# Scan tiles of 4 states x 32 channel rows with B and C spread through DRAM, and four of 32 drives on GpSimd

### What does this kernel compute?

```python
x = x + mixer(layernorm(x)); x = x + ffn(layernorm(x))

# mixer: 8 heads, 32 inner channels per head, 16 states per channel
xin, z = split(einsum('blhd,hde->blhe', xh, W_in))
xc = silu(conv_b + causal_conv_of_4_taps(xin, conv_w))
dtr, Bm, Cm = split(einsum('blhd,hde->blhe', xc, W_xp))     # 1 + 16 + 16
dt = softplus(einsum('blhr,hrd->blhd', dtr, W_dt) + b_dt)
A = -exp(A_log)
h_t = exp(dt_t * A) * h_(t-1) + dt_t * B_t * xc_t            # over 1024 tokens
y_t = sum over states of h_t * C_t
out = einsum((y + Dp * xc) * silu(z), W_out)

# ffn: 8 experts, 128 -> 256 -> 128
gates = softmax over the top 2 of (x @ Wr + br), 0 elsewhere
out = sum over e of gates_e * (relu(x @ W1_e + b1_e) @ W2_e + b2_e)
```

### Which lines change?

A tile now holds 4 states of 32 rows instead of 16 states of 8 rows. Four tiles (the four quarters of the states) use the same 32 rows of dt and of dt*xc, so a set of rows is fetched once for four tiles, into one of six places, repeated over the states by the DMA; one copy is written to DRAM instead of five. B and C differ between the four quarters: both are copied from PSUM to SBUF, written to DRAM four times and fetched as four tiles each per chunk. The decay goes to a ring of its own of six places, the drive to a ring of four places in SBUF, and four of a chunk's 32 drives (tiles 5, 13, 21, 29) are made on POOL. The three PSUM banks of the drives are gone: the experts have two banks for the hidden layer and two for the output in every chunk, and the router has one of its own. The projections alternate between both `ps_ab` banks. All slot tables are set anew.

```diff
-AHEAD = 8
-DRB = 3
+SETS = 6
+DEC = 6
+DRV = 4
+POOL_DRIVES = (5, 13, 21, 29)
...
-        cmat = sb("cmat", [P, 2, TOK])
-        rows = sb("rows", [P, 2, AHEAD, TOK])
-        spread = nc.dram_tensor("spread", [2, 2, NT, COPIES, P, TOK], F32, kind="Internal").ap()
+        rows = sb("rows", [P, 2, SETS, TOK])
+        decay = sb("decay", [P, DEC, TOK])
+        drive = sb("drive", [P, DRV, TOK])
+        bc_own = sb("bc_own", [P, 2, TOK])
+        bc = sb("bc", [P, 2, NQ, TOK])
+        spread = nc.dram_tensor("spread", [2, 2, NT, P, TOK], F32, kind="Internal").ap()
+        bc_all = nc.dram_tensor("bc_all", [2, 2, NQ * H, NS, NS, TOK], F32, kind="Internal").ap()
...
+            def spread_bc(c, w, par):
+
+                sp.wait_ge(s_bc[w], c + 1)
+                nonneg(sp, s_pr if w else s_h, DI * (c - 1))
+                for k in range(NS):
+                    sp.dma_start(bc_all[par, w, :, k, :, :], bc_own[:, w, :]).then_inc(s_bw[w], 16)
+
+            def fetch_set(c, T, R, par):
+
+                n = 2 * NS * c + NS * T + R
+                old = n - SETS
+                for w, used in ((0, s_de), (1, s_h)):
+                    sp.wait_ge(s_wr[w][T], 16 * (c + 1))
+                    if old >= 0:
+                        sp.wait_ge(used, DI * (old // (2 * NS)) + DT * (old % (2 * NS) // NS) + DT - NS + old % NS + 1)
+                    source = spread[par, w, T, 32 * R:32 * R + 32, :].unsqueeze(1).to_broadcast([32, NS, TOK])
+                    sp.dma_start(rows[:, w, n % SETS, :], source).then_inc(s_ld[w][n % SETS], 16)
+
+            def fetch_bc(c, w, S, par):
+
+                sp.wait_ge(s_bw[w], 16 * NS * (c + 1))
+                if c > 0:
+                    sp.wait_ge(s_pr if w else s_h, DI * (c - 1) + DT + NS * S + NS)
+                source = bc_all[par, w, H * S:H * S + H, :, :, :].rearrange("h l m t -> (h l m) t")
+                sp.dma_start(bc[:, w, S, :], source).then_inc(s_bl[w][S], 16)
...
-                pool.tensor_tensor(prod[:, n_mod(i), :], state[:, n_mod(i), :], cmat[:, par, :],
+                S = tile_of(i)[1]
+                if i < DT and i % NS == 0:
+                    pool.wait_ge(s_bl[1][S], 16 * (c + 1))
+                pool.tensor_tensor(prod[:, n_mod(i), :], state[:, n_mod(i), :], bc[:, 1, S, :],
                                    ALU.mult).then_inc(s_pr, 1)
+
+            def drives(c, i):
...
+                nonneg(pool, s_h, n - DRV + 1)
+                pool.tensor_tensor(drive[:, n % DRV, :], rows[:, 1, place, :], bc[:, 0, S, :],
+                                   ALU.mult).then_inc(s_dp, 1)
...
                     if cb is not None:
                         product(cb, i, bpar)
+                        if i + DRV - 1 in POOL_DRIVES:
+                            drives(cb, i + DRV - 1)
...
-                act.activation(rows[:, 0, i % AHEAD, :], rows[:, 0, i % AHEAD, :], ACT.Exp,
-                               scale=neg_a[:, d:d + 1]).then_inc(s_de, 1)
+                act.wait_ge(s_ld[0][place], count)
+                nonneg(act, s_h, n - DEC + 1)
+                act.activation(decay[:, n % DEC, :], rows[:, 0, place, :], ACT.Exp,
+                               scale=neg_a[:, i:i + 1]).then_inc(s_de, 1)
...
             def drives(c, i, par):
 
+                if i in POOL_DRIVES:
+                    return
...
-                nonneg(dve, s_h, n - DRB + 1 + (i < 2))
-                dve.tensor_tensor(ps_dr[i % DRB][:, :], rows[:, 1, i % AHEAD, :], ps_ab[par][:, :],
+                nonneg(dve, s_h, n - DRV + 1)
+                dve.tensor_tensor(drive[:, n % DRV, :], rows[:, 1, place, :], bc[:, 0, S, :],
                                   ALU.mult).then_inc(s_dr, 1)
...
-                dve.tensor_tensor_scan(state[:, n_mod(i), :], rows[:, 0, i % AHEAD, :], ps_dr[i % DRB][:, :],
+                dve.tensor_tensor_scan(state[:, n_mod(i), :], decay[:, n % DEC, :], drive[:, n % DRV, :],
                                        initial, ALU.mult, ALU.add).then_inc(s_h, 1)
```

More of the change, by code:

```diff
@@ L84 @@
[L84 to L94, removed]
+PE_AT = dict(turn=1, in0=4, in1=5, in2=5, in3=6, dtr=14, dt0=14, dt1=15, c=17, b=20, y=4, out=5, turn2=9,
+             route=13)
@@ new lines @@
+ACT_AT = dict(norm=0, xnT=1, cv0=4, cv1=8, silu=11, dtr=11, sp00=12, sp01=13, sp02=14, sp10=17, sp11=17,
+              sp12=18, c=18, b=21, norm2=10, turn2=11, expo=15)
+DVE_AT = dict(stat0=0, stat1=1, stat2=2, dt0=34, dt1=42, gate0=43, gate1=10, x2=15, cstat0=15, cstat1=16,
+              cstat2=16)
+POOL_AT = dict(rstd=0, mul0=17, mul1=20, rstd2=6)
+SP_AT = dict(xt=3, store=13, residual=10, spread00=14, spread10=17, spread01=26, spread11=20, bc0=25, bc1=16)
+SET0_AT = [20, 27, 31, 31]
+SET1_AT = [8, 9, 12, 12]
@@ new lines @@
+B_AT = [28, 33, 37, 40]
+C_AT = [30, 37, 43, 44]
+ROUTE_AT = [25, 26, 27, 28, 30, 31, 31, 32, 32, 33, 34, 35, 36, 36, 37, 38, 38]
+HIDDEN_AT = [13, 13, 17, 17, 17, 17, 18, 19, 22, 23, 23, 24, 28, 31, 31, 31]
+RELU_AT = [12, 12, 15, 15, 16, 18, 21, 23, 24, 26, 28, 30, 30, 30, 31, 31]
+EXPERT_AT = [16, 16, 17, 18, 19, 19, 23, 23, 28, 28, 31, 31, 32, 33, 33, 33]
+SCALE_AT = [19, 19, 23, 27, 30, 30, 35, 35]
+ADD_AT = [20, 25, 26, 28, 34, 34, 46, 47]
+HIDDEN_LAST = [12, 16, 16, 16, 17, 17, 18, 18, 18, 18, 18, 21, 28, 28, 30, 31]
@@ L96 @@
+RELU_LAST = [14, 14, 14, 14, 15, 15, 19, 19, 21, 23, 30, 32, 35, 38, 40, 40]
+EXPERT_LAST = [16, 17, 18, 18, 18, 18, 18, 18, 25, 25, 30, 31, 32, 39, 40, 40]
+SCALE_LAST = [19, 19, 20, 25, 32, 41, 44, 44]
+ADD_LAST = [18, 20, 21, 31, 31, 41, 48, 50]
 Y_AT = 6
 K_ID, K_YSEL = 0, 128
-K_HM1 = K_YSEL + NQ * 32
+K_HM1 = K_YSEL + 32
 K_HM2 = K_HM1 + H
@@ L105 @@
 K_HMX = K_HM3 + H
-K_TURN = K_HMX + H
-K_END = K_TURN + P
-COPIES = 5
+K_END = K_HMX + H
 C_CB = 0
@@ L114, with tile_of @@
 C_END = C_WO + NT * DH
-def channel(i):
+def tile_of(i):
     return i // DT, i % DT // NS, i % NS
@@ L204, in build @@
         acc = sb("acc", [P, TT, P])
-        ps_dr = [ctx.enter_context(nc.psum_tensor(f"ps_dr{i}", [P, TOK], F32)) for i in range(DRB)]
         ps_ab = [ctx.enter_context(nc.psum_tensor(f"ps_ab{i}", [P, TOK], F32)) for i in range(2)]
         ps_y = ctx.enter_context(nc.psum_tensor("ps_y", [P, TOK], F32))
-        ps_c = [ctx.enter_context(nc.psum_tensor(f"ps_c{i}", [P, TOK], F32)) for i in range(2)]
-        r_lg, r_eq, r_lg2 = (ps_c[1][:, TT * E * k:TT * E * (k + 1)].rearrange("p (t e) -> p t e", t=TT)
+        ps_h = [ctx.enter_context(nc.psum_tensor(f"ps_h{i}", [P, TOK], F32)) for i in range(2)]
+        ps_o = [ctx.enter_context(nc.psum_tensor(f"ps_o{i}", [P, TOK], F32)) for i in range(2)]
+        ps_r = ctx.enter_context(nc.psum_tensor("ps_r", [P, TOK], F32))
+        r_lg, r_eq, r_lg2 = (ps_r[:, TT * E * k:TT * E * (k + 1)].rearrange("p (t e) -> p t e", t=TT)
                              for k in range(3))
         ident = cst[:, K_ID:K_ID + P]
-        ysel = cst[:, K_YSEL:K_YSEL + NQ * 32].rearrange("p (q m) -> p q m", q=NQ)
+        ysel = cst[:, K_YSEL:K_YSEL + 32]
         head_of_in = cst[:, K_HM1:K_HM1 + H]
-        head_of_ch = cst[:, K_HM2:K_HM2 + H]
         head_of_x = cst[:, K_HMX:K_HMX + H]
-        turn = cst[:, K_TURN:K_TURN + P]
         order = cst[:, K_ORD:K_ORD + TT * E].rearrange("p (t e) -> p t e", t=TT)
@@ L241, in build @@
         s_xc = sem("xc_silu")
-        s_b = sem("b_ready")
-        s_c = sem("c_ready")
+        s_bc = [sem("b_ready"), sem("c_ready")]
+        s_bw = [sem("b_written"), sem("c_written")]
+        s_bl = [[sem(f"{name}_loaded_{S}") for S in range(NQ)] for name in ("b", "c")]
         s_spa = sem("softplus_act")
@@ L247, in build @@
         s_wr = [[sem(f"spread_{w}{T}") for T in range(NT)] for w in range(2)]
-        s_ld = [[sem(f"{name}_rows_{r}") for r in range(AHEAD)] for name in ("dt", "dx")]
+        s_ld = [[sem(f"{name}_rows_{r}") for r in range(SETS)] for name in ("dt", "dx")]
         s_de = sem("decay_ready")
         s_dr = sem("drive_ready")
+        s_dp = sem("drive_of_pool_ready")
         s_h = sem("state_ready")
@@ L313, in steps, with set_of @@
             step(None, None, None, n_chunks - 1, 0)
-        def fetched(c, i):
-            return 16 * (DI // AHEAD * c + i // AHEAD + 1)
+        def set_of(c, i):
+            T, S, R = tile_of(i)
+            n = 2 * NS * c + NS * T + R
+            return n % SETS, 16 * (n // SETS + 1)
         def nonneg(eng, s, value):
@@ L349, in spread_out @@
                     nonneg(sp, s_h, DI * (c - 1))
[L350 to L369, removed]
+                sp.dma_start(spread[par, w, T, :, :], val[:, w, T, :]).then_inc(s_wr[w][T], 16)
+            def spread_bc(c, w, par):
[4 more added lines that the diff above has]
+            def fetch_set(c, T, R, par):
+                n = 2 * NS * c + NS * T + R
+                old = n - SETS
[11 more added lines that the diff above has]
+                sp.dma_start(bc[:, w, S, :], source).then_inc(s_bl[w][S], 16)
             def opening():
@@ L376, in opening @@
```

(156 more changed lines are left out.)

126 lines of the change are left out of this document (50 added, 76 removed).

### Where does the old version spend its time?

One profiled execution on the slowest core, in us unless ns is written; L12 is line 12 of the kernel. 1 busy time (PEld: TensorE's weight loads), 2 busy tenths in 40 slices (PEclk: granted clock), 3 DMA queues, 4 the chain that ended last, 5 costly groups with the idle time before them and its releaser, 6 DMA issues. The chain is left out here.

```text
span 669.0 us, 8684 instructions
## 1 busy us (share of the span) xinstructions
PE 544.7 (81%) x2448; PEld 275.4 (41%) x2448; DVE 537.5 (80%) x890; ACT 435.6 (65%) x867; POOL 438.7 (66%) x402
## 2 busy tenths in 40 slices
PE   4708562789998989988999799898999895898696
PEld 1203110334552555444543455344635453355364
DVE  4248799999989978999999978998899889884300
ACT  2424842497679856796789566976788575483254
POOL 0025575477878778678867866877877777586133
PEclk9957675799999979999999999998999797899699
DMA  7399999988998899789988997889988997750000
GB/s 217 115 292 394 327 309 393 323 265 293 392 358 278 286 391 344 232 278 370 391 298 278 345 397 262 278 294 380 338 263 288 363 389 245 234 195 0 17 1 16
DMA packets 110134, 186.15 MB, mean 278 GB/s; under 512 B 9902, under 2 KB 23366, under 8 KB 110086
## 3 DMA queue, kind: packets, MB, share of 16 engines
q1 hardware_dynamic: 110086, 185.60, 80.5%
HBM read 141.52 MB, written 44.04 MB: 277 GB/s over the span
## 5 line engine op out<-in xcount | busy, mean ns | idle before, releaser
L422 POOL TENSOR_TENSOR prod<-state,cmat 128x512 f32<-128x512 f32 x256 | 320.4, 1272 | 114.1 <-DVE state L850 105.0
L490 ACT ACTIVATE rows<-rows,neg_a 128x512 f32<-128x512 f32 x256 | 176.2, 719 | 46.3 <-DMA rows<-spread 46.2
L831 DVE TENSOR_TENSOR ps_dr<-rows,ps_ab 128x512 f32<-128x512 f32 x256 | 173.0, 676 | 25.4 <-DMA rows<-spread 20.2
L850 DVE TENSOR_TENSOR_SCAN state<-rows,carry,ps_dr 128x512 f32<-128x512 f32 x128 | 162.5, 1270 | 7.7 <-ACT rows L490 6.7
L850 DVE TENSOR_TENSOR_SCAN state<-rows,ps_dr 128x512 f32<-128x512 f32 x128 | 154.9, 1210 | 17.1 <-ACT rows L490 16.9
L743 PE MATMUL ps_c<-xn2T,w 128*128 128x512 f32 x224 | 126.0, 645 | 9.1 <-ACT hid L528 9.1
L762 PEld LDWEIGHTS ps_c<-w,hid 128*128 128x128 f32 x896 | 115.2, 199 | 31.4 <-issue 29.7
L762 PE MATMUL ps_c<-w,hid 128*128 128x128 f32 x896 | 126.6, 289 | 0.0
L528 ACT ACTIVATE hid<-ps_c,b 128x512 f32<-128x512 f32 x112 | 77.2, 689 | 60.1 <-PE ps_c L743 59.6
L469 POOL TENSOR_TENSOR acc<-scaled,acc 128x512 f32<-128x512 f32 x56 | 71.2, 1271 | 32.1 <-ACT scaled L538 31.5
L656 PE MATMUL ps_y<-prod,cst 128*32 128x512 f32 x512 | 73.0, 641 | 18.2 <-POOL prod L422 18.2
(11 more groups left out here) (135 smaller groups left out, 525.9 us busy)
## 6 DMA issues: line engine op xcount, KB each, us to landing
rows<-spread SPq DMA_DIRECT2D x512, 256.0 KB, 6.2
spread<-val SPq DMA_DIRECT2D x32, 1280.0 KB, 9.7
xt<-x_in SPq DMA_DIRECT2D x8, 256.0 KB, 5.1
xres<-x_in SPq DMA_DIRECT2D x8, 256.0 KB, 5.8
block_out<-acc SPq DMA_DIRECT2D x8, 256.0 KB, 5.5
w<-w_in SPq DMA_DIRECT2D x1, 1024.0 KB
cw_b<-conv_w_in SPq DMA_DIRECT2D x1, 512.0 KB, 5.4
cst<-consts_in SPq DMA_DIRECT2D x1, 226.0 KB, 2.7
```

The costliest lines, as they stand in the source:

```text
L422: pool.tensor_tensor(prod[:, n_mod(i), :], state[:, n_mod(i), :], cmat[:, par, :], ALU.mult).then_inc(s_pr, 1)
L490: act.activation(rows[:, 0, i % AHEAD, :], rows[:, 0, i % AHEAD, :], ACT.Exp, scale=neg_a[:, d:d + 1]).then_inc(s_de, 1)
L831: dve.tensor_tensor(ps_dr[i % DRB][:, :], rows[:, 1, i % AHEAD, :], ps_ab[par][:, :], ALU.mult).then_inc(s_dr, 1)
L850: dve.tensor_tensor_scan(state[:, n_mod(i), :], rows[:, 0, i % AHEAD, :], ps_dr[i % DRB][:, :], initial, ALU.mult, ALU.add).then_inc(s_h, 1)
```

### How fast was the old version?

| what | before |
|---|---|
| time of three runs | median 666.42 us (665.95 to 668.66) |
| the profiled execution | 670.83 us, span 669.0 us |
| PE busy | 544.7 us (81%) |
| DVE busy | 537.5 us (80%), 890 instructions |
| POOL busy | 438.7 us (66%), 402 instructions |
| ACT busy | 435.6 us (65%) |
| DMA queue of SP | 185.60 MB, 80.5% of 16 engines' span |
| granted TensorE clock, mean | 0.913 |

### What happened to the run time?

Slower: a run takes 35.7% more time than it did.

The changed kernel takes 904.76 us (904.11 to 905.9, 3 runs) where the kernel before takes 666.42 us: 1.357 times as long, 95% interval 1.352 to 1.362.

What follows compares the result with a forecast made beforehand. VectorE and POOL were taken to exclude each other: 117 us a chunk, 107 after overlap; eight chunks 856 us, plus 44 ahead and 60 behind, less 10, about 950 us, range 860 to 1050.

Steps and rivals of the forecast that it cites:

- a 128x4 operation: VectorE operation of 161 ns median that took 1.25 us, ending just after POOL's products; taken to show the engines can exclude each other.
- The sum: Whole kernel: eight chunks give 856 us, plus 44 us ahead and 60 us behind, less 10 us, about 950 us.
- 117 us of summed durations: Per chunk: VectorE's 28 drives (19 us) and 32 scans (40 us) plus 46 POOL operations (58 us), adding up instead of overlapping.
- 9% overlap: Neighbouring operations in a chunk overlap by some 9% (drive and scan of 1.94 us start 1.77 us apart), leaving 107 us.
- 44 us ahead of the first scan: Start of the kernel before its first scan, taken from the profile before the change: 44 us.
- 60 us behind the last: End of the kernel after its last scan, taken from the profile before the change: 60 us.
- The 10 us taken off for the first chunk's missing additions: First chunk: its additions are missing, so 10 us were subtracted from the total.
- Cheaper transfers gain nothing: Steady chunks: taking three quarters of the row transfers away gains nothing once VectorE and POOL work adds up.
- The way to the other side: Strongest contrary case: two-SBUF-input operations do not exclude POOL, a chunk takes 64.5 us, the kernel about 620 us; faster 0.13.
- Four drives on POOL: Per chunk, 4 of 32 drives move from VectorE (676 ns each) to POOL, counted there at 1.27 us each.

### Why was the prediction right?

The forecast was 950 us in a range of 860 to 1050, with slower at 0.85; the kernel before measures 666.42 us and the changed one 904.76 us.

**Main cause.** Every drive and scan now reads two SBUF tensors while POOL reads SBUF, and the two engines then work in turns. Moving only these operands to SBUF in the kernel before, with its tiles, transfers and slot tables kept, gave 818.3 us with the scans' operand alone and 925.3 us with the drives' as well, against 665.4 us. Replacing POOL's 256 products in the changed kernel by writes that read nothing gave 676.7 us. That kernel also leaves POOL less to do (371.3 us busy for 731.0), but its 74 drives that ran beside such writes alone took 681 ns at most, with both inputs in SBUF. The prediction inferred from a 128x4 operation, which had waited for POOL in the trace before, that operations with two SBUF inputs would do the same. That held, but the operation was thin ground for it: it reads one SBUF tensor, and only 3 of its 8 executions were held up (1.25 to 1.32 us). It showed that the engines can exclude each other and not that a second SBUF input makes them do so; that the moved operands show.

The Trainium skill, page "SBUF — State Buffer", section "Who interferes with whom", states that a VectorE instruction with two SBUF inputs contends with a GpSimd instruction that reads SBUF and not with one that only writes it. The runs agree in both halves: scans of 2.2 us in the median beside products that read, scans of 1.2 to 1.3 us in the median, and no longer than 1.28 us beside memsets alone, in the kernel whose products only write.

**The sum.** The prediction gave a chunk 107 us from 117 us of summed durations less 9% overlap, 44 us ahead of the first scan and 60 us behind the last. From 38.5 us to 848.9 us the changed kernel ran 8 chunks less one tile, 101.7 us a chunk; 38.5 us lie ahead and 53.4 us behind. Of the 47.7 us between 950 and the span of 902.3 us, about 36 are the chunks, 5.5 the opening, 6.6 the end. The 10 us taken off for the first chunk's missing additions were too many: it took 99.0 us to the next chunk's first scan (38.5 to 137.5 us), some 3 us less than the later ones. The mis-sized term is the overlap of 9%, read from neighbours on one engine. At a change of turn a product ends 1.06 us after the scan before it, a scan 1.08 us after POOL's operation and a drive 0.55 us after, so a chunk's 46 POOL operations, 32 scans and 28 drives make 46 x 1.06 + 32 x 1.08 + 28 x 0.55 = 99 us, which is 16% under 117 and near the 101.7 measured. This is an estimate of the level only: the same sum gives 97 us for the kernel with all drives on VectorE, which took 100.8 us a chunk.

**Cheaper transfers gain nothing.** The prediction said so of the steady part, and that is nearly right: traffic fell from 185.60 to 84.80 MB, but between first and last scan the changed kernel took only 7 us less than the old one with both operands moved (925.3 us against 904.8 us in all). In the kernel before, VectorE's drives had waited 20 us for rows in all, and a kernel in which VectorE is 91% busy has no use for faster rows. What the prediction left out were the two ends. The separate PSUM banks of the experts stand as a likely reason for the 10 us behind the last scan; that was not isolated.

**The way to the other side.** A kernel without exclusion was put at 620 us. With only the products' reads gone it took 676.7 us, and there POOL's other reads still lengthened some scans to 2.3 us. What no exclusion at all would give was not run.

**Four drives on POOL.** The sum took each at 1.27 us on POOL in place of 0.68 us on VectorE, which over 32 drives would be 19 us lost. With all 32 on VectorE the kernel took 902.3 us, the same within its interval: a drive that left POOL took 0.55 us of hold-up away from VectorE and added 0.65 us of work, and POOL spent more time waiting for scans (122.0 us before its products, for 71.1).

### What carries over to other kernels?

When two engines are both near their limit, look at where each operand lies before adding up busy times. Here a PSUM operand in each VectorE operation was what let POOL run beside it, and taking the drives out of their three PSUM banks alone cost 153 us on 665. If a changed kernel shows operations with the old minimum and a much larger median, with no wait ahead of them, compare the ends of the two engines' operations in the timeline, and test by moving one operand, not by undoing the whole change.

### What did the runs show of the hardware?

- The exclusion does not appear as a wait. VectorE's idle time before drives and scans was 17 us in the changed kernel and 50 us before, while its busy time rose by 280 us.
- Small POOL operations are held as well: the copies of four columns that took 187 ns in the median before took 1114 ns in the changed kernel.
- A POOL operation that only writes (a memset of 128x512, 0.52 us) neither lengthened a drive or a scan nor was it lengthened as a rule: its median was 524 ns, its shortest 514 and its longest 987 ns.
- TensorE was granted 0.796 of its full clock in the mean where it had 0.913 before, between the levels of 1.2 and 2.4 GHz, while its busy share fell from 81% to 68%; its hidden-layer products of 128x512 took 725 ns in the mean for 645 ns. Between the first and the last scan they were not on the path: VectorE had under 20 us of idle time before its drives and scans.
